# One replicated load of the value rows for 128 partitions in place of eight, in a two-layer RWKV, mixture-of-experts and attention kernel

### Which function is being tuned?

```python
r = xr @ Wr
k = xk @ Wk
v = xv @ Wv
w = time_decay + jnp.tanh(xw @ decay_w1) @ decay_w2
w_log = -jnp.exp(w)
...
def fwd_step(S, inp):
    rt, kt, vt, wt = inp
    S = jnp.exp(wt)[..., None] * S + kt[..., None] * vt[..., None, :]
    return (S, jnp.einsum('bhk,bhkv->bhv', rt, S))
...
def bwd_step(S, inp):
    rt, kt, vt, wt = inp
    y = jnp.einsum('bhk,bhkv->bhv', rt, S)
    S = jnp.exp(wt)[..., None] * (S + kt[..., None] * vt[..., None, :])
    return (S, y)
y = (y_f + y_b)
```

### What does the change do?

Each group's eight loads become one load over 128 partitions; the source repeats each head's two rows, taken as one run of 1024 elements, over its 16 keys. The 128 loads become 16, the bytes stay (512 KB for a group), and VectorE's wait counts one load for a group instead of eight. Buffers, waits before the loads, and the order of the queue stay.

```diff
                 src = v_dram.rearrange("(c h q j) t -> c q h j t", c=C2, h=HC, q=K // VQ)[c, q]
-                for h in range(HC):
-                    sp.dma_start(v_rep[h * K:(h + 1) * K, n % VR],
-                                 src[h].rearrange("(o j) t -> o j t", o=1).broadcast_to([K, VQ, T])).then_inc(v_rep_in[n % VR], 16)
+                sp.dma_start(v_rep[:, n % VR].rearrange("p j t -> p (j t)"),
+                             src.rearrange("h j (o t) -> h o (j t)", o=1).broadcast_to([HC, K, VQ * T])).then_inc(v_rep_in[n % VR], 16)
...
-                dve.wait_ge(v_rep_in[n % VR], 16 * HC * (n // VR + 1))
+                dve.wait_ge(v_rep_in[n % VR], 16 * (n // VR + 1))
```

### What did one profiled run look like?

One profiled execution on the slowest core, in us unless ns is written; L12 is line 12 of the kernel. 1 busy time (PEld: TensorE's weight loads), 2 busy tenths in 40 slices (PEclk: granted clock), 3 DMA queues, 4 the chain that ended last, 5 costly groups with the idle time before them and its releaser, 6 DMA issues. The chain is left out here.

```text
span 391.1 us, 5488 instructions; the slowest of 8 cores (385.2 to 391.1 us)
## 1 busy us (share of the span) xinstructions
PE 338.8 (87%) x1928; PEld 205.9 (53%) x1928; DVE 284.9 (73%) x453; ACT 152.5 (39%) x303; POOL 69.4 (18%) x75
## 2 busy tenths in 40 slices
PE   0795748999999988999999580899899999998996
PEld 0522213666666656666666360464444447776675
DVE  3899979999788996899994677499974342194112
ACT  1354443222222221222223540553775562547751
POOL 3372650000001220223510054310000000300000
PEclk9999887999999998999999956699999999999999
DMA  6997779899999999992007821000000000000001
GB/s 150 268 263 256 172 153 235 213 259 313 270 303 297 291 312 317 317 280 74 15 14 259 278 62 60 0 2 1 2 0 3 0 2 0 2 0 2 3 2 55
DMA packets 20860, 53.80 MB, mean 138 GB/s; under 512 B 7184, under 2 KB 11952, under 8 KB 19168
## 3 DMA queue, kind: packets, MB, share of 16 engines
q1 hardware_dynamic: 17616, 42.09, 39.2%
q0 software_dynamic: 2784, 11.02, 8.9%
q10 hardware_dynamic: 432, 0.34, 0.3%
HBM read 54.08 MB, written 6.03 MB: 154 GB/s over the span
## 5 line engine op out<-in xcount | busy, mean ns | idle before, releaser
L1101 PE MATMUL b_bank<-b_up_w,b_xgT 128*128 128x384 f32 (+2 forms) x300 | 80.6, 416 | 0.6 <-ACT b_xgT L898 0.6
L1101 PEld LDWEIGHTS b_bank<-b_up_w,b_xgT 128*128 128x128 f32 x300 | 52.6, 191 | 31.7 <-issue 13.5
L1134 PE MATMUL b_bank<-b_down_w,b_work 128*128 128x256 f32 x180 | 48.7, 400 | 1.2 <-ACT b_work L889 1.2
L1685 ACT ACTIVATE b_prob<-b_bank 128x384 f32<-128x384 f32 (+1 forms) x72 | 35.4, 542 | 14.5 <-PE b_bank L1867 14.3
L882 ACT ACTIVATE b_work<-b_bank 128x384 f32<-128x384 f32 (+1 forms) x30 | 13.9, 464 | 66.7 <-PE b_bank L1101 65.0
L712 DVE TENSOR_TENSOR_SCAN b_fwd<-consts,b_kv 128x512 f32<-128x512 f32 x32 | 38.8, 1213 | 0.0
L714 DVE TENSOR_TENSOR_SCAN b_bwd<-b_kv,consts 128x511 f32<-128x511 f32 x32 | 38.3, 1196 | 0.0
L1134 PEld LDWEIGHTS b_bank<-b_down_w,b_work 128*128 128x128 f32 x180 | 31.1, 192 | 10.3 <-issue 5.8
L1764 PE MATMUL b_bank<-b_xh,ffn 128*128 128x512 f16 x96 | 30.4, 379 | 0.0
L1863 PE MATMUL b_bank<-b_qT,b_kz 96*128 96x192 f16 (+4 forms) x128 | 27.3, 273 | 2.2 <-ACT b_prob L1685 2.0
L1019 PE MATMUL b_bank<-b_work 128*128 128x512 f16 x66 | 19.6, 455 | 10.9 <-ACT consts L929 7.5
(11 more groups left out here) (256 smaller groups left out, 563.5 us busy)
## 6 DMA issues: line engine op xcount, KB each, us to landing
b_up_w<-in_ffn_up SPq DMA_DIRECT2D x8, 1408.0 KB, 13.8
b_v_rep<-scratch_v SPq DMA_DIRECT2D x128, 64.0 KB
b_down_w<-in_ffn_down SPq DMA_DIRECT2D x8, 768.0 KB, 14.7
b_v_rep<-in_ffn_up SPq DMA_DIRECT2D x4, 768.0 KB, 5.3
b_xg<-scratch_xg SPq DMA_DIRECT2D x15, 128.0 KB
scratch_yg<-b_work SPq DMA_DIRECT2D x15, 128.0 KB
scratch_xg<-b_bwd SPq DMA_DIRECT2D x1, 1536.0 KB, 12.3
ffn<-in_ffn_down SPq DMA_DIRECT2D x1, 1536.0 KB
```

What stands on the lines that cost most here:

```text
L1101: ins = pe.matmul(ps[:, to:to + size], xgT[:, j % 2, c], up_w[:, j % NW, c, first:first + size], start=c == 0, stop=c == C2 - 1)
L1134: ins = pe.matmul(bank[6][:, 0:D], hidT[0:size, j % 2, m], down_w[0:size, j % NW, m], start=m == 0, stop=m == HT0 - 1)
L1685: act.activation(prob[i % 2][:, heads[0]:heads[0] + len(heads), 0:width], src, ACT.Exp, scale=0.25).then_inc(s["exp_out"], 1)
```

### What were the times without the change?

| | |
|---|---|
| median of 3 executions | 395.11 us (394.5 to 396.39) |
| profiled execution, its time | 392.81 us |
| profiled execution, span of its slowest core (core 7) | 391.1 us |
| spans of the eight cores | 385.2 to 391.1 us |
| TensorE busy | 338.8 us (87%) |
| VectorE busy | 284.9 us (73%) |
| ScalarE busy | 152.5 us (39%) |
| GpSimd busy | 69.4 us (18%) |
| value loads (`b_v_rep<-scratch_v`) | 128 issues of 64 KB, SyncE |
| SyncE's queue in all | 17616 packets, 42.09 MB, 39.2% of the 16 DMA engines' span |

### What did the forecast say?

It took TensorE, busy without a gap, and full DMA engines at 293 GB/s to bound the experts' stage. 0 for the steady part and about -1.3 us at the start gave 393.8 us, range 389.5 to 397.0 us.

### Faster or slower?

Change in run time: +2.7%.

| | before | after |
|---|---|---|
| median | 394.81 us (394.09 to 396.39) | 405.97 us (403.52 to 420.78) |
| ratio after to before | | 1.027, 95% interval 1.022 to 1.032 |
| spans of the eight cores, profiled execution | 385.2 to 391.1 us | 386.8 to 401.8 us |

The 420.78 us is one execution of four, in which half of the cores had a lower granted clock; the ratio leaves it out.

A forecast was written before the change was run, and what follows sets the result against it.

The forecast's parts named there:

- the steady part: Stage of experts and recurrence: change put at 0, since the same bytes must pass full DMA engines at 293 GB/s.
- TensorE does not stop for weights or values: Stage of experts and recurrence: TensorE is busy without a gap, so freeing SyncE earlier is off the path.
- one issue of about half a microsecond takes the place of eight: SyncE's queue, each group: eight issues holding it 4.2 us become one, freeing SyncE some 3.7 us earlier.
- the last scatters: Ahead of the steady stretch: the last token scatter lands 1 to 2 us sooner, about -1.3 us at the start.
- strongest way to a slower kernel: 512 KB burst delays tokens or weights 0.3 us in some 13 groups: about 399 us; slower by over 0.5%: 0.17.

### Why was the prediction wrong: the load ran on half of the DMA engines?

The prediction was 393.8 us, and the kernel took 405.97 us. The main cause: the new load's outermost dimension is 8 (heads) where that of each old load was 16 (repeats), and this put all value rows on 8 of the 16 DMA engines. With one load for a group, the kernel took 405.97 us at an outermost dimension of 8 and 391.96 us at 16; with eight loads it took 405.05 us at 8 and 394.81 us at 16. With two loads for a group, each of outermost dimension 4, it took 432.83 us in one execution.

The Trainium skill, page "DMA: Bandwidth & Descriptors", section "Why a DMA increments its semaphore by 16 and not by 1", says that the slowest dimensions of both access patterns set the number of engines, as the largest number up to 16 that divides both, and that a load issued as these are takes the lowest-numbered ones. The runs agree: by packets counted, a load closed on 8 engines with the dimension of 8 (16592 packets in the queue against 17616, 8 fewer for each of 128 loads). A time that rises to 432.83 us at a dimension of 4, with more than four of the value rows' packets under way in only 5% of the time, fits engines that are the same for every load. No trace here tells which numbers they have.

Point by point:

- The prediction put the steady part at 0, since the same bytes still have to pass the full DMA engines. This step failed. It took the 16 engines as one pipe. The bytes were the same, 42 MB in SyncE's queue, but the value rows lay on half of the engines: their packets took 593 us together before, 37 us on each of 16 engines, and 487 us after, 61 us on each of 8 (slowest cores). Weights and tokens use all engines, by the count of closing packets. That such a transfer ends with its slowest engine is argued, and the trace fits: TensorE waited 2.22 us for weights and 6.81 us for tokens on the slowest core, while the DMA share between 120 and 160 us fell from 1.0 to 0.86 and then 0.72. The experts' stage grew from 147.0 to 152.7 us in the mean of the cores, which is 5.7 of the 7.1 us by which their mean span grew, and by 9.4 us on the longest one (149.5 to 158.9 us). As each core stalls differently, the spread of the cores widened from 6 to 15 us, and the slowest one is what is measured.
- It said that TensorE does not stop for weights or values. For values this held on the slowest core; on one other core VectorE waited for them once, 2.1 us. For weights and tokens the slack of the prefetch was read from a queue on 16 engines, and it did not last on 8.
- It said that one issue of about half a microsecond takes the place of eight, and that SyncE is free 3.7 us earlier. This was right in size, a median of 0.61 us for 4.2 us. It was not kept: later issues of tokens took up to 6.08 us, against 0.85 us at most before (slowest cores). With the single load on 16 engines they took 0.33 to 0.76 us.
- It said that with three issues the values are asked for by about 43 us and out of the way before the last scatters, which then land 1 to 2 us sooner. This failed too. The three issues took until 44.7 us, and the packets of these first loads ran until 58.4 us on the slowest core, where they had run until 56.5 us; the last scatter is issued at 53 us. At 46 to 48 us the engines were 0.54 busy, where they had been 0.90. The wait for the last scatter grew from 3.2 to 3.9 us in the mean of the cores. That the half use of the engines is the cause of this part is not shown: with eight loads for a group on 8 engines the mean wait was 3.5 us, and with the single load on 16 engines 4.0 us, with the experts' first up matmul at 61.4 to 66.5 us on its cores, against 60.5 to 65.1 us before. That last kernel issued its loads 3 us later, behind doubled stores, so it does not settle what an early load could gain here, and the cause stays open.
- Its strongest way to a slower kernel was a burst of 512 KB that holds up the tokens or weights behind it, at 399 us. This was the right victim with the wrong cause. The burst alone, on 16 engines, gave 391.96 us.

What the change was worth apart from the engines is a gain of about half a per cent (ratio 0.995, interval 0.991 to 0.999, with two extra stores in the price). It came in the steady part, not at the start: the mean stage went from 147.0 to 145.7 us and the longest from 149.5 to 147.5 us, and the wait of about 2 us for a tile of tokens that two of the cores had in the kernel before is gone, while the first up matmul came 1.8 us later in the mean.

### What carries over to other kernels?

When several loads are merged into one, compare the outermost dimensions of source and destination before and after; a repeat that stood outermost may move inside, and here a count of 8 heads in its place halved the engines. Read the DMA share in a stretch with work waiting: with the value rows on half of the engines it was 0.54 and 0.62 at 46 to 48 us, where it had been 0.90. A share near one half with loads in the queue is a reason to suspect a lopsided load rather than a lack of bandwidth, and the count of packets in the queue can settle it. The same bytes are the same cost only when they lie on the same engines.

### What did the runs show that was not expected?

With one load for a group on 16 engines the other transfers landed sooner than in the kernel before: `up_w` in 8.5 us for 13.8 (median) and `down_w` in 9.5 us for 14.7, at the same bytes. The DMA share between 80 and 140 us on the slowest core was 0.82 to 0.90, where it had been about 1.0, at 278 to 293 GB/s. In both kernels the value rows travel in 2048 packets of 4 KB. What made the queue lighter (fewer closing packets, the freed issuer, the spread of each load over several heads' rows, or the second copy of the rows) was not tried.
